# Two-layer attention kernel: the value products of the last stage move in time, zero matmuls are put between the first of them, and the last flush starts earlier

**Profiler page.** One profiled execution on the slowest core, in us unless ns is written; L12 is line 12 of the kernel. 1 busy time (PEld: TensorE's weight loads), 2 busy tenths in 40 slices (PEclk: granted clock), 3 DMA queues, 4 the chain that ended last, 5 costly groups with the idle time before them and its releaser, 6 DMA issues.

```text
span 1885.0 us, 26021 instructions; the slowest of 8 cores (1870.9 to 1885.0 us)
## 1 busy us (share of the span) xinstructions
PE 1752.3 (93%) x9314; PEld 890.5 (47%) x9314; DVE 1813.1 (96%) x1946; ACT 1736.6 (92%) x2410; POOL 376.7 (20%) x485
## 2 busy tenths in 40 slices
PE   9999999999999999999999988788888888888888
PEld 6777666664444444444444443333333333333333
DVE  6899999999999999999999989999999999999998
ACT  7888888889999999999999969999999999999997
POOL 3373221002222222222222220000010000000010
PEclk8888999999999999999999989999999999999999
DMA  5000000003444244442444430000000000000000
GB/s 112 1 1 1 1 1 2 1 1 63 71 69 69 54 67 70 68 71 54 67 71 66 78 67 0 1 1 1 1 1 1 0 1 1 1 0 1 1 0 14
DMA packets 43914, 54.20 MB, mean 29 GB/s; under 512 B 4024, under 2 KB 41672, under 8 KB 43720
## 3 DMA queue, kind: packets, MB, share of 16 engines
q0 software_dynamic: 29328, 40.71, 13.1%
q1 hardware_dynamic: 14456, 11.83, 2.9%
HBM read 2.90 MB, written 0.59 MB: 2 GB/s over the span
## 4 chain that ended last, share of the span: by engine, by line
PE 54%; ACT 27%; DVE 10%; issue 9%; POOL 0%; ACTq 0%; DVEq 0%; POOLq 0%
ACT ps L821 18%; PE ps L454 18%; PE ps L523 15%; PE ps L532 13%; DVE negm L912 5%; ACT p_third L821 4%; DVE psum_p L899 3%; PE ps L621 2%; ACT p_late L821 2%; PE ps L499 2%; ACT p_early L821 1%; PE ps L643 1%; DVE absd L868 1%; ACT p L760 1%; PE ps L665 1%
## 5 line engine op out<-in xcount | busy, mean ns | idle before, releaser
L912 DVE TENSOR_REDUCE negm<-ps 128x1 f32<-128x1024 f32 x648 | 740.4, 1217 | 15.0 <-PE ps L621 14.4
L621 PE MATMUL ps<-qs,th 128*128 128x512 f32 x1296 | 480.2, 453 | 117.7 <-ACT ps L821 66.1
L821 ACT ACTIVATE ps<-ps,negm 128x1024 f32<-128x1024 f32 x432 | 471.4, 1091 | 4.5 <-DVE negm L912 4.2
L899 DVE TENSOR_TENSOR psum_p<-p,psum_p 128x1536 f32<-128x1536 f32 (+1 forms) x288 | 434.4, 1576 | 3.1 <-ACT p L760 3.1
L760 ACT ACTIVATE p<-ps 128x1024 f32<-128x1024 f32 x432 | 411.5, 1028 | 23.6 <-PE ps L523 21.4
L868 DVE CUSTOM_DVE_ANT_1 absd<-ps,absd 128x920 f32<-128x920 f32 (+1 forms) x360 | 380.2, 1115 | 27.7 <-PE ps L454 25.5
L454 PE MATMUL ps<-psd,th 128*128 128x460 f32 (+3 forms) x1440 | 387.2, 413 | 2.6 <-DVE part L868 1.7
L621 PEld LDWEIGHTS ps<-qs,th 128*128 128x128 f32 x1296 | 196.7, 191 | 383.1 <-ACT ps L821 228.6
L523 PE MATMUL ps<-th,ph 98*128 98x512 f32 x1296 | 361.0, 413 | 2.1 <-DVE part L868 1.4
L708 ACT ACTIVATE absd<-ps 128x920 f32<-128x920 f32 (+1 forms) x360 | 328.7, 941 | 28.9 <-PE ps L454 14.6
L454 PEld LDWEIGHTS ps<-psd,th 128*128 128x128 f32 (+1 forms) x1440 | 258.6, 199 | 126.0 <-DVE part L868 61.3
(11 more groups left out here) (103 smaller groups left out, 916.4 us busy)
## 6 DMA issues: line engine op xcount, KB each, us to landing
q<-p POOLq DMA_DIRECT2D x138, 192.0 KB, 3.0
q<-p_more POOLq DMA_DIRECT2D x69, 192.0 KB, 3.0
x_sb<-x SPq DMA_DIRECT2D x9, 256.0 KB, 6.7
qs<-warm SPq DMA_DIRECT2D x12, 144.0 KB, 2.6
th<-warm SPq DMA_DIRECT2D x1, 1152.0 KB, 14.8
psd<-warm SPq DMA_DIRECT2D x1, 1152.0 KB, 19.9
qs<-warm SPq DMA_DIRECT2D x1, 1152.0 KB, 8.7
qs<-qk SPq DMA_DIRECT2D x6, 192.0 KB, 3.0
```

Of the source, the lines that this page charges most:

```text
L621: mm = nc.tensor.matmul(buffer(r)[:, c, :], th[:, t * 128:(t + 1) * 128], qs[:, at:at + BANK], start=True, stop=True)
L821: nc.scalar.activation(to, scores, ACT.Exp, bias=negm[:, s, n, j:j + 1], accum_out=ssum[:, s, n, j:j + 1]).then_inc(t_exp, 1)
L899: nc.vector.tensor_tensor(total, mine, total, ALU.add).then_inc(p_summed, 1)
L912: nc.vector.tensor_reduce(negm[:, s, n, j:j + 1], buffer(r).rearrange("p a n -> p (a n)"), AX.X, ALU.max, negate=True).then_inc(t_max, 1)
```

**Old kernel.**

| what | before |
|---|---|
| median of 3 runs (lowest to highest) | 1878.68 us (1875.28 to 1930.41) |
| profiled execution, its own time | 1886.76 us |
| its span on the slowest core (core 7) | 1885.0 us |
| spans of the 8 cores | 1870.9 to 1885.0 us |
| busy over the span: PE, DVE, ACT | 93%, 96%, 92% |
| DVE `chunk_max` L912, 648 in number | 740.4 us busy, 15.0 us idle before them, 14.4 of it until PE's scores L621 |
| PE pieces L643 | 1152 matmul records |
| PE flushes L665 | 288 matmul records |

**Reference program.**

```python
n = h * w                                            # 9216
scores = jnp.einsum('bcn,bcm->bnm', theta, phi)      # layer 0
att = jax.nn.softmax(scores, axis=-1)
y = jnp.einsum('bnm,bcm->bcn', att, g)
...
attn = jnp.einsum('bnd,bdm->bnm', q, k)              # layer 1
attn = jax.nn.softmax(attn, axis=-2)
out = jnp.einsum('bcm,bnm->bcn', v, attn)
return out.reshape(B, C, H, W) + x
```

**Modification.** The table `FILL_AFTER` is made per group instead of per piece. The first three groups (one, one and two tiles) spread their pieces evenly until the next group is ready. A full group puts pieces at every second slot, 14 of them ahead of the flush and two behind it with three further slots left out. From the first slot after the last value projection until six slots into the ninth tile, three matmuls of a zero tile (128x128) on itself are issued into bank 7, without starting or ending its accumulation, behind every second slot in a row that has no piece. In the last flush the tiles go in order: the flush matmuls of a tile follow the leftover pieces of that tile, where before all leftover pieces came first.

```diff
-    for t in range(T - 1):
-        ready = GROUPS[GROUP_OF[t]].stop * NJ + READY
-        for piece in range(len(PIECES)):
-            at = max(at + (2 if piece < len(PIECES) - 1 else 3) if ready < (T - 4) * NJ else at + 1, ready)
+    for i, tiles in enumerate(GROUPS[:-1]):
+        ready, pieces = tiles.stop * NJ + READY, len(tiles) * len(PIECES)
+        for n in range(pieces):
+            if ready >= (T - 4) * NJ:
+                at = max(at + 1, ready)
+            elif pieces < GT1 * len(PIECES):
+                at = ready + (GROUPS[i + 1].stop - tiles.stop) * NJ * n // pieces
+            else:
+                at = ready + 2 * n + 3 * (n >= 14)
             if at < T * NJ:
-                FILL_AFTER[divmod(at, NJ)] = (t, piece)
+                FILL_AFTER[divmod(at, NJ)] = (tiles.start + n // len(PIECES), n % len(PIECES))
+
+    WARM_AFTER, since = [], 0
+    for at in range(max(V_AFTER) + 1, (GROUPS[2].stop + GT1) * NJ + READY):
+        since = 0 if divmod(at, NJ) in FILL_AFTER else since + 1
+        if since == 2:
+            WARM_AFTER.append(divmod(at, NJ))
+            since = 0
...
+            def keep_warm():
+                for _ in range(3):
+                    nc.tensor.matmul(ps[:, 7, 0:128], warm[:, :], warm[:, :], start=False, stop=False, skip_group_check=True)
...
-                    if t == NF - 1:
-                        for n in (T - 2, T - 1):
+                    for n in tiles:
+                        if t == NF - 1 and n >= T - 2:
                             for piece in range(len(PIECES)):
                                 if (n, piece) not in FILL_AFTER.values():
                                     fill(n, piece)
-                    for n in tiles:
                         for h in range(2):
                             mm = nc.tensor.matmul(buffer(r)[C * h:C * h + C, 0, 0:EXTRA], vw[:, n % KEPT, 2, :],
...
                 if (t, j) in FILL_AFTER:
                     fill(*FILL_AFTER[t, j])
+                if (t, j) in WARM_AFTER:
+                    pe.wait_ge(v_out, V_JOBS)
+                    keep_warm()
```

**Forecast.** VectorE's row maxima were taken to bound the last stage. Gains of 4.5 (steady part), 3 (clock) and 0.9 us (end) sum to 8.4 us; a little less was taken for the zero matmuls, giving 1871 us, range 1862 to 1880.

**Outcome.** Change in run time: -0.29%.

| what | before | after |
|---|---|---|
| median (lowest) of 8 runs each | 1878.58 us (1875.24) | 1871.29 us (1869.68) |
| ratio, with its 95% interval | | 0.9971 (0.9962 to 0.9981) |
| spans of the cores, profiled execution | 1870.9 to 1885.0 us | 1866.9 to 1871.1 us |
| last stage, first to last `chunk_max`, by core | 764.1 to 768.1 us | 762.2 to 762.3 us |
| mean PEclk from 1095 to 1225 us, by core | 0.91 to 0.97 | 1.00 on all eight |

What follows compares the result with a forecast made beforehand.

Steps and rivals of the forecast that it cites:

- What sets the pace: Last stage: VectorE's row maxima run one after another, so only its waits for scores and the very end can be won.
- within 2%: Whole kernel: chance 0.97 that the time stays within 2%, against 0.01 faster and 0.02 slower by over 2%.
- The early stretch: Early in the last stage: if spread pieces and zero matmuls hold the granted clock, about 3 us come back.
- the first slots: Early in the last stage: the first slots stay as they are, with no gain counted.
- My two stretches: Early in the last stage: 40 us with lowered clock, where maxima were busy 35.3 us and 4.7 us were missing.
- The steady part: Later last stage: 13 waits, 6.2 us, put down to flushes with pieces on either side; moving pieces returns about 4.5 us.
- The end: Last flush, 1.21 us after all pieces: three tiles go ahead of the last weights, a quarter remains, 0.9 us goes.
- The fear that did not come true: Last stage: zero matmuls and pieces fill TensorE, some 20 delay maxima 0.5 us each, steady part gains nothing: about 1886 us.

**Why the prediction was right, and where it was not.**

**The outcome and its cause.** The kernel went from 1878.58 to 1871.29 us, ratio 0.9971 (0.9962 to 0.9981). The main cause is the zero matmuls early in the last stage. Without them TensorE has so little to do there that its clock is granted at half speed, 1.2 GHz, for some microseconds, and VectorE, which sets the pace, waits for scores. The proof is a kernel with the zero matmuls alone, everything else as before: its last stage took 761.8 to 762.3 us from first to last row maximum on every core with the clock at 1.00, against 764.1 to 768.1 us before and 762.2 to 762.3 us with the whole change. The whole change without the zero matmuls took 763.9 to 770.4 us, with the clock below full speed again. The Trainium skill, in TensorE: Matmul & The Clock Gate, Part 1, puts it as "the default state is throttled, and activity releases the throttle"; the trace agrees, since matmuls that compute nothing took the mean granted clock from 0.91 to 0.97 up to 1.00.

**What sets the pace.** I took VectorE's row maxima as the bound and their idle time as all that could be won. That was right: 15.0 us of idle time on the profiled core, of which the change could win only a part, made "within 2%" all but certain.

**The early stretch: right mechanism, undersized.** I gave 3 us to holding the clock and said that the first slots would stay as they were. Core by core the stage became 1.8 to 5.9 us shorter (764.1 to 762.3, and 768.1 to 762.2), 3.7 us by the medians of the eight cores. On core 7, the one that I had read, it was 5.9 us. Its clock fell three times, in the second, fifth and ninth tile, which took 12.55, 12.26 and 12.51 us before and 10.64, 10.45 and 10.49 us after. My two stretches held the second and the third fall, 3.8 us together; the first, 1.9 us, lay in the slots that I took as fixed (the second tile took 12.5 to 13.1 us on six of the eight cores before, 10.64 to 10.65 on all of them after). No reason was given for putting that term at nothing, and the clock stood at 0.53 there, from 1120 to 1131 us. Besides, the time is that of the slowest core, and the clock fell more often on some cores than on others; so a remedy that makes all cores equal is worth more to the kernel than its gain on a middling core.

**The steady part: wrong.** In the later part of the stage VectorE waited for scores once per flush, 13 times 0.48 us; I put that down to a flush with pieces on either side and expected 4.5 of 6.2 us back from moving the pieces away. It gave nothing: 6.1 us in 13 waits after the change, and the same with the pieces of full groups moved alone. The step that failed is from "nearly once per group" to "the pieces beside the flush". The flush takes one of three turns in the buffer ring. The next scores must wait until ScalarE has gone through the next buffer, and the flush's own length does not set that moment: with three quarters of the flush left out, TensorE itself waited 0.51 us for ScalarE and VectorE still waited 0.51 us. The trace before could have raised this rival but not decided it: the scores behind a flush begin 0.17 us after an exponential of ScalarE ends, and at the same time 0.04 us after the flush ends.

**The end: about the right size, partly by luck.** I gave 0.9 us to the flush matmuls moved ahead of the last weights (`vw` of the last tile). From the start of the last weights to the end of the last addition it went from 5.6 to 4.6 us by the median of the eight cores. Most of that hangs on when the clock falls. Where the clock stayed at 1.00 to the end, the old end took 3.97 to 3.98 us (in the kernels with zero matmuls alone and with moved pieces alone) and the new one 3.69 to 3.70, so the step itself is worth 0.3 us: 0.65 us less of flush on TensorE, most of it hidden behind VectorE's additions. Where the clock fell in TensorE's wait for the last weights or just behind it, the last four pieces took 2.5 to 3.7 us in place of 1.95, and there a shorter tail saves more. That wait became shorter too, 2.35 us in place of 3.0. My estimate left the clock out here.

**The fear that did not come true.** Three zero matmuls take 0.83 us (six records) rather than 0.65, in 23 places, and I allowed 0.5 us of delay for each. They delayed next to nothing: with the zero matmuls alone the fifth to eighth tile took 42.04 us, as on cores without them whose clock held there (42.03 to 42.07), and in the whole change 42.15. They stand where TensorE would wait for ScalarE to free a buffer anyway. (The 1886 us that I gave for this case do not quite follow from its own terms: 1878.7 + 20 x 0.5 - 3 - 0.9 is 1884.8.)

**The sum.** The sum 4.5 + 3 + 0.9 = 8.4 us came out near the measured 5.5 to 7.3 us because one term that was nothing and one that was too small went opposite ways. That is luck: the predicted 1871 us is closer to the measured 1871.29 than the reasoning deserved.

**What to carry to other kernels.**

Before a wait is put down to the work beside it, look at what the waiting instruction's own release is: here it was a buffer that ScalarE had to free, and three quarters of a flush could go without moving it (0.51 us of waiting in place of 0.47). Where one engine paces a stage and TensorE has slack, look at the granted clock in short stretches and on every core, not on the page of one: here a TensorE with little to do was slowed to 1.2 GHz until it became the bound, and dummy matmuls in its waits brought that back at a cost of 0.1 us or less per four tiles. Here, too, work taken off TensorE in such a stage made the stage 14 to 21 us slower.

**What the runs showed of the hardware that I had not expected.**

The granted clock fell while TensorE was far from idle. Before the change, on core 4, it was busy 6.56 of the 10 us ahead of a fall, with no wait over about 1.0 us. In the steady part, leaving out 12 of the 16 records of each flush (0.65 us in some 42) brought the clock down to 1.2 GHz behind a flush again and again, and cost 14 to 21 us over the stage, where the arithmetic of the work removed said zero or a gain. What decides when the clock falls, the runs do not show.

The moments of these falls differ from core to core in the same execution (764.1 to 768.1 us for the same instructions), and the difference vanished with the falls: 762.2 to 762.3 us on eight cores.
